# A tower of attention and expert layers with a graph gate: node scores spread by wide operations, the last sort rounds behind the node table, experts' outputs weighed by VectorE and ScalarE

### What is the reference?

```python
h = (x_flat @ W_gat).reshape(M, HEADS, NUM_EXPERTS)          # M = 4096 nodes, 4 heads, 4 experts
a_src, a_dst = (h * att_src).sum(-1), (h * att_dst).sum(-1)
e = leaky_relu(a_src[src] + a_dst[dst], 0.2)                 # 262144 edges and one loop a node
e_max = segment_max(e, dst); ee = exp(e - e_max[dst]); denom = segment_sum(ee, dst)
agg = segment_sum(h[src] * (ee / denom[dst])[:, :, None], dst).reshape(M, 16) + b_gat
scores = layernorm(agg, ln_gamma, ln_beta).reshape(M, HEADS, NUM_EXPERTS).mean(1)
w = softmax(top_k(scores, 2))
out = sum over the 4 experts ei of g_ei * (gelu(x @ W1[ei] + b1[ei]) @ W2[ei] + b2[ei])
h = layernorm(x + out)
```

### What was edited?

1. The table is written as rows (p, c) instead of (c, p): 3072 bytes in one piece from each partition. `read_list` makes the row number (low seven bits of the node shifted up, high five bits below).
2. Gathers go in groups of 4 places (`ASK`) instead of 16; the longest list asks for 39 groups, 156 gathers.
3. `v_kept` moves from VectorE to ScalarE. Of the two layer norms before the table, scaling and adding alternate, and `lnh`'s sums stand ahead of the table's addition.
4. Rounds 20 to 23 of the sort stand behind the table and `th`'s copies (`FIRST_SORT`, `list_end_ready`); places 0 to 159 are read first.
5. `AD` comes from one copy of the scores to PSUM, four multiplications of 6144 elements into `by_node` (in the place of the experts' outputs, which come later), and four reductions over the 32 nodes.
6. `gates_of`: gamma's product and the sum over heads stand in the waits for ScalarE; the reciprocal and beta then work on 4 values a node, not 16.
7. Experts 0 and 1 are weighed by VectorE for half of the nodes at a time (1024 elements), 2 and 3 in place by ScalarE, 64 activations of 64 elements, each with its gate as scale. GpSimd has no part in it.

```diff
-EARLY_SORT, MIDDLE_SORT = 14, 20
+EARLY_SORT, FIRST_SORT = 14, 20
+FIRST_PLACES = 8 * FIRST_SORT
+ASK_BITS = 2
+ASK = 1 << ASK_BITS
@@ read_list
-def read_list(G, dve, o):
+def read_list(G, dve, o, c=slice(0, PART)):
...
-    o.then(dve.tensor_scalar(G.src_i[:, :], G.key_i[:, :], NTOK - 1, None, ALU.bitwise_and))
+    o.mark(dve.tensor_scalar(G.src_i[:, c], G.key_i[:, c], P - 1, 5, ALU.bitwise_and, ALU.logical_shift_left))
+    o.then(dve.tensor_scalar(G.key_i[:, c], G.key_i[:, c], NTOK - 1, 7, ALU.bitwise_and, ALU.logical_shift_right))
+    o.then(dve.tensor_tensor(G.src_i[:, c], G.src_i[:, c], G.key_i[:, c], ALU.bitwise_or))
@@ attention1: sync, scalar, vector
-        sp.dma_start(A["table"].rearrange("(c p) f -> p c f", p=P), G.tab[:, :, :]).then_inc(G.table_out, 16)
+        sp.dma_start(A["table"].rearrange("(p c) f -> p c f", p=P), G.tab[:, :, :]).then_inc(G.table_out, 16)
+            if k >= 1:
+                v_kept(k - 1)        # scalar, behind its copy of VT's group k
+        v_kept(NG - 1)
-        v_kept(2)
-        sort_list(G, dve, o, range(MIDDLE_SORT, PART // 8))
-        v_kept(3)
-        read_list(G, dve, o)
+        read_list(G, dve, o, slice(0, FIRST_PLACES))
...
+        dve.sem_inc(G.list_ready, 1)
         lnh.apply(dve)
         th.vector(dve, G)
+        sort_list(G, dve, o, range(FIRST_SORT, PART // 8))
+        read_list(G, dve, o, slice(FIRST_PLACES, PART))
+        dve.sem_inc(G.list_end_ready, 1)
@@ graph_and_experts: scalar
+        def scaled_experts(g, q):
+            act.wait_ge(gates_s, g + 1)
+            for c in range(g * H2 + q * (H2 // 2), g * H2 + (q + 1) * (H2 // 2)):
+                for e in BY_ACT:
+                    ins = act.activation(part_of(e, c), part_of(e, c), ACT.Copy, scale=gates[:, c, e:e + 1])
+            ins.then_inc(scaled_s, 1)
         gate(0)
-        for g in range(2):
-            act.wait_ge(mix_s, g + 1)
-            squares(g)
+        scaled_experts(0, 0)
         rescale(last, 1)
-        root(0)
-        gate(1)
-        act.wait_ge(mix_s, 3)
-        squares(2)
-        act.wait_ge(by_pool, 1)
-        squares(3)
+        scaled_experts(0, 1)
+        gate(1)
+        squares(0)
+        scaled_experts(1, 0)
+        scaled_experts(1, 1)
+        root(0)
+        squares(1)
         root(1)
@@ nodes_of_list
-        for c in range(NC):
-            for h in range(HEADS):
-                to, score = own_score[h // 2][:, h % 2, :], G.tab[:, c, 20 + h:21 + h]
-                if c == 0:
-                    f.mark(dve.tensor_scalar(to, at_node[:, c, :], score, None, ALU.mult))
-                else:
-                    f.mark(dve.scalar_tensor_tensor(out=to, in0=at_node[:, c, :], scalar=score, in1=to,
-                                                    op0=ALU.mult, op1=ALU.add))
-            f.wait()
-        for i in range(2):
-            f.mark(dve.tensor_copy(AD[:, 2 * i:2 * i + 2, :], own_score[i]))
-        f.wait()
+        f.then(dve.tensor_copy(own_score, G.tab[:, :, 20:24]))
+        for h in range(HEADS):
+            f.then(dve.tensor_tensor(by_node, at_node[:, :, :], own_score[:, :, h:h + 1].to_broadcast([P, NC, PART]),
+                                     ALU.mult))
+            f.then(dve.tensor_reduce(AD[:, h, :], by_node.rearrange("p c n -> p n c"), AX_X, ALU.add))
@@ vector, the end
-        for g in range(2):
-            mix(dve, o, g)
-            dve.sem_inc(mix_s, 1)
+        first_experts(0)
         merge_half(dve, f, last, 1)
-        sum_groups(0)
+        last_experts(0)
         gates_of(dve, f, 1)
+        sum_half(0)
+        first_experts(1)
         scale_groups(0)
-        mix(dve, o, 2)
-        dve.sem_inc(mix_s, 1)
-        sum_groups(1)
+        last_experts(1)
+        sum_half(1)
         scale_groups(1)
```

More of the change, by code:

```diff
@@ L1770, in _ @@
         mask(NT - 1)
[L1771 removed]
+        sort_list(G, dve, o, range(EARLY_SORT, FIRST_SORT))
         for k in range(4):
@@ L1802, in _, with scaled @@
         lnw.sum_ready_for_act(dve)
-        lnw.scale(dve)
+        lnw.invert(dve)
+        groups = [slice(g * LC, (g + 1) * LC) for g in range(LG)]
+        def scaled(g):
+            c = groups[g]
+            dve.tensor_tensor(xa[:, c, :], xb[:, c, :], lnw.inv[:, c].unsqueeze(2).to_broadcast([P, LC, D]), ALU.mult
+                              ).then_inc(lnw.normed, 1)
+        scaled(0)
         for g in range(LG):
-            c = slice(g * LC, (g + 1) * LC)
+            if g + 1 < LG:
+                scaled(g + 1)
+            c = groups[g]
             dve.wait_ge(lnw.normed, g + 1)
@@ L1964, in half, with part_of @@
         return slice(g * H2, (g + 1) * H2)
-    def mix(eng, o, g):
-        c = slice(g * LC, (g + 1) * LC)
-        for e in range(EXP1):
-            o.then(eng.tensor_tensor(Y[:, c, :], G.xo[:, c, e * D:(e + 1) * D],
-                                     gates[:, c, e:e + 1].to_broadcast([P, LC, D]), ALU.mult))
-            o.then(eng.tensor_tensor(mixed[:, c, :], Y[:, c, :], G.tm[:, c, :] if e == 0 else mixed[:, c, :], ALU.add))
+    BY_ACT = range(2, EXP1)
+    def part_of(e, c):
+        return G.xo[:, c, e * D:(e + 1) * D]
     block = Part()
@@ L2312, in gates_of @@
         dve.sem_inc(sq_a, 1)
+        f.mark(dve.tensor_tensor(weighed[:, c, :], agg[:, c, :], same(gp["gamma"]), ALU.mult))
         dve.wait_ge(sq_b, g + 1)
@@ L2351, in _, with first_experts, last_experts, sum_half @@
         asked = [dve.value_load(G.asked[0:1, j:j + 1], min_val=16, max_val=16 * CW) for j in range(NCH)]
-        def sum_groups(g):
-            for i in range(2 * g, 2 * g + 2):
-                c = slice(i * LC, (i + 1) * LC)
-                dve.wait_ge(y_s, i + 1)
-                o.mark(dve.tensor_reduce(ln_sum[:, c], Y[:, c, :], AX_X, ALU.add))
-            o.wait()
+        def first_experts(g):
+            c = half(g)
+            for e in range(BY_ACT.start):
+                o.then(dve.tensor_tensor(Y[:, c, :], part_of(e, c), gates[:, c, e:e + 1].to_broadcast([P, H2, D]), ALU.mult))
+                o.then(dve.tensor_tensor(mixed[:, c, :], Y[:, c, :], G.tm[:, c, :] if e == 0 else mixed[:, c, :], ALU.add))
+        def last_experts(g):
+            c = half(g)
+            dve.wait_ge(scaled_s, 2 * g + 2)
+            for e in BY_ACT:
+                o.then(dve.tensor_tensor(mixed[:, c, :], mixed[:, c, :], part_of(e, c), ALU.add))
+            dve.sem_inc(mix_s, 1)
+        def sum_half(g):
+            dve.wait_ge(y_s, g + 1)
+            o.then(dve.tensor_reduce(ln_sum[:, half(g)], Y[:, half(g), :], AX_X, ALU.add))
             dve.sem_inc(sum_s, 1)
```

68 lines of the change are left out of this document (35 added, 33 removed).

### Where does the old version spend its time?

One profiled execution on the slowest core, in us unless ns is written; L12 is line 12 of the kernel. 1 busy time (PEld: TensorE's weight loads), 2 busy tenths in 40 slices (PEclk: granted clock), 3 DMA queues, 4 the chain that ended last, 5 costly groups with the idle time before them and its releaser, 6 DMA issues.

```text
span 921.8 us, 10710 instructions
## 1 busy us (share of the span) xinstructions
PE 421.3 (46%) x3533; PEld 325.9 (35%) x3533; DVE 602.0 (65%) x2231; ACT 232.9 (25%) x490; POOL 208.5 (23%) x214
## 2 busy tenths in 40 slices
PE   5993765467455789777786430000001148400000
PEld 5873765446442155456663220000001136400000
DVE  4999999467798999877989786222231001552487
ACT  2689585055121312231012310000000024000121
POOL 0000000000000000010000377777777300017405
PEclk9997779685596789987798565555555568555555
DMA  9100000100000000010000101111112500011002
GB/s 185 32 1 2 1 2 1 20 9 1 3 1 1 0 2 2 1 30 1 1 1 1 21 10 11 10 10 10 10 10 44 6 0 1 1 70 10 6 0 46
DMA packets 30779, 13.19 MB, mean 14 GB/s; under 512 B 25321, under 2 KB 30057, under 8 KB 30449
## 3 DMA queue, kind: packets, MB, share of 16 engines
q0 software_dynamic: 6144, 2.37, 4.3%
q1 hardware_dynamic: 21664, 9.04, 4.1%
q10 hardware_dynamic: 2904, 0.98, 0.8%
HBM read 8.48 MB, written 3.90 MB: 13 GB/s over the span
## 4 chain that ended last, share of the span: by engine, by line
DVE 21%; another core or an unknown queue 16%; PE 10%; issue 4%; POOL 2%; DMA 1%; ACT 1%; DVEq 0%; ACTq 0%; POOLq 0%
DVE bank L2238 4%; PE bank L2068 3%; DVE state_x L1765 2%; PE bank L2055 2%; PE bank L1536 2%; POOL node_rows L2035 2%; DVE xb L1972 1%; DVE xa L1970 1%; PE bank L1556 1%; DVE segment_rows L2278 1%; DVE state_x L1762 1%; PE bank L1596 1%; PE bank L1608 1%; PE bank L1586 1%
## 5 line engine op out<-in xcount | busy, mean ns | idle before, releaser
L2024 POOL DMA_INDIRECT gathered<-node_table,list_src_i x160 | 156.7, 979 | 155.9 <-issue 155.9
L2068 PE MATMUL bank<-e_w,masked_scores 128*128 128x64 f32 x256 | 37.5, 319 | 174.2 <-DVE state_x L2392 173.4
L2068 PEld LDWEIGHTS bank<-e_w,masked_scores 128*128 128x128 f32 x256 | 36.7, 233 | 178.0 <-DVE state_x L2392 173.6
L431 ACT ACTIVATE dst_one_hot<-dst_lo,sign_edges 128x256 bf16<-128x256 bf16 x224 | 90.8, 511 | 16.7 <-PE bank L488 16.7
L488 PE MATMUL bank<-dst_one_hot 128*128 128x128 bf16 x1024 | 72.0, 244 | 39.6 <-DVE dst_one_hot L558 39.6
L2238 DVE SCALAR_TENSOR_TENSOR bank<-list_node_one_hot,node_rows_own,bank 128x192 f32<-128x192 bf16 x124 | 43.3, 418 | 67.7 <-remote 65.9
L488 PEld LDWEIGHTS bank<-dst_one_hot 128*128 128x128 bf16 x1024 | 70.7, 112 | 41.0 <-DVE dst_one_hot L558 40.6
L558 DVE TENSOR_SCALAR dst_one_hot<-dst_hi 128x256 bf16<-128x256 bf16 x512 | 76.1, 344 | 0.3 <-ACT edge_keys_then_tokens L415 0.3
L2392 DVE TENSOR_TENSOR state_x<-bank,e_b 128x512 f32<-128x512 f32 x16 | 11.0, 691 | 84.9 <-remote 45.4
L2035 POOL DMA_INDIRECT node_rows<-segment_table,segment_end_i x32 | 30.7, 959 | 109.1 <-DMA segment_table<-segment_rows 99.7
L2093 ACT ACTIVATE edge_weight_and_decay<-edge_weight_and_decay 128x512 f32<-128x512 f32 x3 | 1.9, 629 | 174.7 <-DVEq L2271 174.7
(11 more groups left out here) (445 smaller groups left out, 1003.3 us busy)
## 6 DMA issues: line engine op xcount, KB each, us to landing
gathered<-node_table,list_src_i POOLq DMA_INDIRECT x160
segment_table<-segment_rows SPq DMA_DIRECT2D x3, 768.0 KB
dst_one_hot<-in_L_ffn_edge_index SPq DMA_DIRECT2D x2, 1024.0 KB, 7.4
out_dram<-edge_keys_then_tokens SPq DMA_DIRECT2D x4, 256.0 KB, 2.6
images_then_col_weights<-in_x SPq DMA_DIRECT2D x2, 441.0 KB
images_then_col_weights<-in_x ACTq DMA_DIRECT2D x2, 441.0 KB
e_w<-in_L_ffn_W SPq DMA_DIRECT2D x6, 128.0 KB, 4.3
node_rows<-segment_table,segment_end_i POOLq DMA_INDIRECT x32
```

The source lines that it names most:

```text
L431: ins = act.activation(hot[q % 2][:, :, 64 + HOTS + k, :], x, ACT.Sign, bias=edge[:, k:k + 1])
L2024: pool.indirect_dma_start(Gt[:, j, :], None, A["table"], bass.IndirectOffsetOnAxis(ap=G.src_i[:, j:j + 1], axis=0)).then_inc(gat[g // per_ ...
L2068: ins = pe.matmul(G.bank[6 + n % 2][:, (u * EXP1 + e) * D:(u * EXP1 + e + 1) * D], HH[:, u, e, h * P:(h + 1) * P], W2[:, e, :], start=True ...
```

### What were the times without the change?

| | us |
|---|---|
| median of 3 runs | 925.54 (923.52 to 925.65) |
| the profiled execution's own time | 923.78 |
| its span | 921.8 |
| VectorE busy | 602.0 (65%) |
| TensorE busy | 421.3 (46%) |
| GpSimd busy | 208.5 (23%) |
| mean granted TensorE clock | 0.698 |

### What was predicted before the run?

Bound: gathers on GpSimd making other engines' completions late until 747.3, then a chain without GpSimd. Gains 20.3 + 1.4 + 4.2 = 25.9 from 923.78 give 897.9; the median lies 1.8 above: 900 us, range 880 to 912.

### Faster or slower?

New time over old: 0.977, so faster.

The changed kernel takes 904.2 us (901.2 to 905.4), the kernel before 925.6 in the same session: 0.977 of it, with an interval of 0.976 to 0.979. Forecast were 900 us in a range of 880 to 912. The profiled execution's span fell from 921.8 to 903.5 us, by 18.3; the forecast's sum was 25.9. One execution in all, of `before_paced` (907.2 us), was slower as a whole and is left out of that kernel's time. I call *stall* the stretch beside the gathers in which completions are seen late, and its end the moment at which VectorE or ScalarE is released by the last late one.

What follows compares the result with a forecast made beforehand.

Steps and rivals of the forecast that it cites:

- That the stall ends by the number of gathers, and where,: Gathers beside the other engines: 156 at 1.42 us each, started earlier, end the late completions at 738.0, over 9.3 us earlier.
- Gathers start 3.6 us earlier: Ahead of the gathers: 1.3 us from the layer norms and 2.3 from the table's write, so gathers start near 516.7.
- by my count they end within 1 us of 499.42: Ahead of the table: with the last copy on ScalarE, the four squares end about as before, later if anything.
- Wide scores: Block making AD: four multiplications of 6.7 us and four sums of 10.9; AD ready at 622, 39 us earlier.
- The rival that they lock out GpSimd: Wide operations hold up the gathers, so the last come 60 us later: 937 us, slower; chance 0.05.
- Chunk 0's sums keep their 48 us: Running sums of chunk 0 on VectorE: late completions still cost 48 us, so they end near 670.
- 36 us more for the 32 matmuls: TensorE's matmuls behind chunk 0: 36 us more until counted, so ScalarE starts group 1 near 706.
- 11 us of progress inside the stall: Expert groups: part of group 1 is done before 738, giving 11 us of the 20.3 gained (0 to 16).
- no progress inside the stall: Rival: slower sums, chunk 0 or matmuls leave all three expert groups to come at 738; 909 to 911 us; chance 0.24.
- The stall is largely gone: Rival: the 128 short operations feed the late completions; without them gain 76 us, 848, or half, 875; chance 0.11.
- Gates: Gates of half 0: two operations move into ScalarE's waits, saving 1.4 us (0 to 2.8).
- The end: Work after the gates of half 0: 46.0 us against 50.25, 4.2 us saved (6 gained to 3 lost).

Runs made afterwards that it cites:

- before_paced: The kernel before (short operations, 160 gathers, old end) with a waited memset behind every gather: 893.6 us, 0.971 of the kernel before.
- last_copy_on_vector: The changed kernel with the last quarter of xb copied by VectorE behind read_list, not by ScalarE: 900.1 us, 0.973 of the kernel before.
- wide_alone: The kernel before with only the wide scores added: 918.6 us, 0.993 of the kernel before.
- groups_of_16: The changed kernel with gathers asked for in groups of 16, 160 gathers instead of 156: 906.6 us, 0.980 of the kernel before.
- short_scores: The changed kernel with the old block of 128 short operations in place of the wide scores: 909.2 us, 0.982 of the kernel before.
- the paced kernels: Kernels in which GpSimd waits for a memset behind every, every second or every fourth gather; 893.6 us on the kernel before, 856.2 to 873.5 on the changed one.
- two_additions_first: The changed kernel with the first two of sixteen expert additions ahead of chunk 0 on VectorE: 900.3 us, 0.975 of the kernel before.
- wait_every_4: The changed kernel with one waited memset behind every fourth gather: 858.0 us, 0.931 of the kernel before.
- the last kernel: paced_where_others_work: changed kernel, xb's last copy on VectorE, waited memset behind every fourth gather and each of the last 16 gathers: 856.2 us, 0.927.

### Why was the prediction right, and where not?

The median lies inside the range. Between the two profiled executions 25.9 us were forecast and 18.3 measured, and single terms missed in both directions, so part of the agreement is luck.

**That the stall ends by the number of gathers, and where,** was right. It was forecast to end at 738.0 and ended at 738.10. Two errors in its term cancelled in part: the start was 518.1 and not 516.7, and the gathers took 1.410 us each (220.0 over 156), not 1.42.

**"Gathers start 3.6 us earlier"** was 1.4 too much. The table's write took 2.33 us to the next issue and not 5.1, a gain of 2.8 for 2.3 forecast. But ahead of it nothing was won and 0.6 lost. The rows of ScalarE and VectorE:

```profile
499.12 0.59 ACT L1662 COPY xb<-bank 128x512 f32<-128x512 f32 x1 [0.81 <-PE bank L1629]
499.61 2.19 ACT L265 ACTIVATE lnv<-xb 128x512 f32<-128x512 f32 x4
...
500.35 2.46 DVE L239 TENSOR_REDUCE lnw_n_sum<-lnv 128x8 f32<-128x512 f32 x4 [3.93 <-ACT lnv L265]
```

The step that failed is "by my count they end within 1 us of 499.42": the squares ended at 501.8, 2.4 later, because the last quarter's copy waits for TensorE's transposition and all four squares stand behind it. VectorE, free of the sort, waited 3.9 us. `last_copy_on_vector` brings the squares' end to 500.3.

**Wide scores.** 6.55 and 10.41 us, for 6.7 and 10.9; ready at 615.3 for 622, since no completion was late until 626. The rival that they lock out GpSimd is out: 55 gathers in 68.29 us are 1.24 each. The Trainium skill, SBUF — State Buffer, section "Who interferes with whom", says that a VectorE instruction with one SBUF input and a `tensor_reduce` on trn2 leave GpSimd alone; the trace agrees with both: the 1.24 us are beside four of each.

**"Chunk 0's sums keep their 48 us" and "36 us more for the 32 matmuls"** were both wrong, and the forecast of 706 for ScalarE's group 1, which began at 709.2, was right by luck, because the two cancel: 27.3 us for the sums and 66.4 for the matmuls. The lateness isn't a rate per completion that holds throughout the stall. At first completions are on time (until 565 us with the short operations, until 626 with the wide ones), then they are late; and matmuls are later, 65 us for 32, while gathers are still issued, than behind the last issue, as before the change.

**"11 us of progress inside the stall"** was 4.5. Mis-sized by a term that was left out: the progress itself was 13.1, and TensorE's clock took 8.6 us of it. `wide_alone` (42.0 us from the stall's end at 748.2 to the last addition) and `groups_of_16` (40.7) lie in the same place or a little below, `short_scores`, with no progress, takes 48.3. The rival *no progress inside the stall* ended near what happened, 4.5 for 0, though for another reason than its own.

**"The stall is largely gone"**, if the 128 short operations fed it, is out by `wide_alone` and `short_scores`: 1.41 us a gather with and without them. What feeds it is GpSimd, issuing a gather every 1.25 us: the paced kernels show that. The short operations bring its begin forward by 60 us (565 for 626), not its end. By its own gain of 76 us this rival stood at 850 and half of it at 888, not at 848 and 875.

**Gates:** 1.4 forecast, -0.35 measured. From the reciprocal to the maximum the gain is there, 846.13 to 851.10, 5.0 us for 6.3. But the products moved into ScalarE's wait completed late themselves: the sum over the heads came 2.69 us after all was due.

```profile
845.61 0.60 DVE L2334 TENSOR_REDUCE gate_scores<-lnv 128x64 f32<-128x256 f32 x1 [2.69 <-remote]
846.13 0.24 DVE L2336 RECIPROCAL gate_s<-gate_s 128x16 f32<-128x16 f32 x1
```

**The end:** 4.8 us for 4.2. ScalarE's 16 activations took 3.93 us, as forecast, and the rival of 0.4 us each is out:

```profile
858.03 3.93 ACT L2128 ACTIVATE state_x<-state_x,gates 128x64 f32<-128x64 f32 x16 [2.42 <-DVEq L2357]
```

What stays open is what it is that gathers and completions share; it isn't the gathers' data, which land on time. That it holds engines back and not only semaphores, `two_additions_first` shows. The Trainium skill, NOTIFIC — the notification-queue block, section 7.1, tells of a block whose full queues can stall the engines that feed them; no run here shows whether this is it.

### What carries over to other kernels?

An engine that issues small gathers as fast as it can may slow every other engine, though these wait for none of its data: look for waits named "remote" that come in multiples of 0.7 us, and for an end of the stall that goes by the number of gathers. Then pace the issuer by one waited operation every few gathers and measure that beside any work on the other engines. Here it was worth 46 us in `wait_every_4` (48 in the last kernel) on top of the change's 21. It also made the block of short operations, for whose sake the wide ones were made, the cheaper form (50 us in `before_paced` for 68), but no run has the short form at a pace of 1.43 us or more, so what that kernel would take is not shown. And work that is moved into a stall gives back less than its duration: ask at which clock TensorE will do what is left.

### What did the runs show that I had not expected?

- With 160 or 156 gathers issued every 1.25 us, the other engines are free 1.41 to 1.42 us a gather behind the first, in seven kernels with and without the short operations (219.6 to 220.6 us for 156, 225.1 to 227.0 for 160).
- Memsets that nobody waits for already pace GpSimd somewhat (mean 1.40 us, 14 us less than the changed kernel): some of them were held up by about 1 us, while the gathers of the changed kernel keep their 1.25 us through the whole stall but for a handful.
- A matmul of 64 columns that should take 0.1 to 0.2 us started every 2.1 to 2.8 us beside the gathers.
